# Staged expert loops written out, and the top-32 attention's mask moved from VectorE into PSUM

### Which function is being tuned?

```python
# L0 feed-forward: 16 experts of width 256, each takes its 128 best tokens, plus one shared expert
# L1 feed-forward: 8 experts of width 256, top 2 with a capacity
# L3 feed-forward: 8 experts of width 128, dense
gate = jax.nn.softmax(jnp.einsum('bsd,de->bse', x, Wg) + bg, axis=-1)
h = jax.nn.relu(jnp.einsum('bsd,edh->bseh', x, W1) + b1)
y = jnp.einsum('bseh,eho->bseo', h, W2) + b2
out = jnp.einsum('bse,bseo->bso', gate, y)

# L3 cross-attention: 4 heads of width 32, only the 32 best of 6404 scores of each row count
scores = jnp.einsum('bthd,bghd->bhtg', Q, K) / np.sqrt(DH)
topv, topi = jax.lax.top_k(scores, K_TOP)          # K_TOP = 32
probs = jax.nn.softmax(topv, axis=-1)
attn = jnp.zeros_like(scores).at[bi, hi, ti, topi].set(probs)
c_t = jnp.einsum('btg,bgd->btd', attn.mean(axis=1), V)

# L1 and L2 cross-attention: plain softmax attention over the context, 8 and 16 heads of width 64
```

### What was edited?

Four things. (1) `expert_sum` has no hardware loop and no staged copy of the weights: every expert is written out, weights are read where they were loaded, in several loads with a semaphore each, and the output matmuls of an expert's half come two units after its last hidden unit, among the next units. In l0f seven units run while the router still works. (2) In l3s, for heads 0 to 2, ScalarE makes relu(-1e25 * score) in bf16, TensorE subtracts it from the score in PSUM by a matmul with minus the identity, and the exponential is taken after that; VectorE's multiplication by (score >= 0) stays in the last head only. The values lag 3 tiles behind the scores instead of 2, the interleaving has another rhythm, and the threshold has three f16 parts. (3) Only head 0's 15 projections come before its first pass; the other 58 are interleaved with it. (4) In l1x and l2x, VectorE takes every second tile of the last unit's sums.

```diff
@@ wide_attention (l1x, l2x, l3a) @@
     by_vector = lambda i: 0 < i < nkt - 1 and i % (2 * RUN if nkt > 8 else RUN) == 0
-    first_vec = min(i for i in range(nkt) if by_vector(i))
-
-    vector_tile = [by_vector(k % nkt) or (k // nkt == U - 1 and nkt > 8 and nkt // 2 < k % nkt < nkt - 1 and k % 2 == 1)
-                   for k in range(n_exp)]
+
+    shared = lambda u: u == U - 1 and nkt > 8
+    vector_tile = [i % 2 == 1 and i < nkt - 1 if shared(u) else by_vector(i) for u in range(U) for i in range(nkt)]
...
                         pr, to = PR[:, k % NP_, :], acc[:, u % 2, 2, :]
-                        if i == first_vec:
@@ expert_sum (l0f, l1f, l3f) @@
     cols = (2 if glu else 1) * F + FC * D
-    uses = 2 * FC
+    uses, LAG = 2 * FC, 2
+    n_units = E * uses
+    lots = [(0, 1)] + [(a, min(a + 4, E)) for a in range(1, E, 4)]
+    lot_of = lambda e: next(i for i, (a, b) in enumerate(lots) if a <= e < b)
+
+    def outputs_due(v):
+
+        for e in range(E):
+            for hf in range(2):
+                at = e * uses + (hf + 1) * FC - 1 + LAG
+                if at == v or (v == n_units - 1 and at > v):
+                    yield e, hf
+
...
-        loaded, staged, used = ph.sem("loaded"), ph.sem("staged"), ph.sem("used")
+        loaded, b_loaded = [ph.sem(f"loaded{i}") for i in range(len(lots))], ph.sem("b_loaded")
...
-                eng.dma_start(w_all[:, :, :], weights).then_inc(loaded, 16)
+                    eng.dma_start(b1_all[:, :], biases).then_inc(b_loaded, 16)
+                for i, (a, b) in enumerate(lots):
+                    eng.dma_start(w_all[:, a:b, :], weights[:, a:b, :]).then_inc(loaded[i], 16)
 
             @block.gpsimd
             def _(eng):
-                eng.sem_inc(used, 1)
                 r["gpsimd"](eng)
-                eng.wait_ge(loaded, 16 * n_load)
-                with eng.Fori(0, E) as e:
-                    eng.wait_ge(used, e + 1)
-                    eng.tensor_copy(w_s[:, :], w_all[:, e, :]).then_inc(staged, 1)
-                    if biases is not None:
-                        eng.tensor_copy(b1_s[:, :], b1_all[:, bass.ds(e, 1)]).then_inc(staged, 1)
 
             @block.tensor
             def _(eng):
-                r["tensor"](eng)
-                with eng.Fori(0, E) as e:
-                    eng.wait_ge(staged, n_load * e + n_load)
-                    u = 0
-                    for hf in range(2):
+
+                def unit(v):
+                    e, u = divmod(v, uses)
+                    hf, c = divmod(u, FC)
+                    if u == 0:
+                        eng.wait_ge(loaded[lot_of(e)], 16)
+                    if v >= 2:
+                        eng.wait_ge(hid_ready, v - 1)
+                    for k in range(2 if glu else 1):
+                        o = k * F + c * P
+                        mm = eng.matmul(gu[:, v % 2, k, :], w_all[:, e, o:o + P],
+                                        env.XT[:, hf * BANK:(hf + 1) * BANK], start=True, stop=True)
+                    mm.then_inc(gu_full, 1)
+
+                def output(e, hf):
+                    eng.wait_ge(hid_ready, e * uses + (hf + 1) * FC)
+                    if e > 0:
+                        eng.wait_ge(y_done, 8 * (e - 1) + 4 * hf + 4)
+                    for q in range(4):
                         for c in range(FC):
-                            if u >= 2:
-                                eng.wait_ge(hid_ready, e * uses + u - 1)
-                            for k in range(2 if glu else 1):
-                                mm = eng.matmul(gu[:, u % 2, k, :], w_s[:, k * F + c * P:k * F + (c + 1) * P],
-                                                env.XT[:, hf * BANK:(hf + 1) * BANK], start=True, stop=True)
-                            mm.then_inc(gu_full, 1)
-                            u += 1
-                    for hf in range(2):
-                        eng.wait_ge(hid_ready, e * uses + (hf + 1) * FC)
-
-                        for q in range(4):
-                            for c in range(FC):
-                                mm = eng.matmul(yo[:, hf, q * P:(q + 1) * P], hid[:, hf, c, q * P:(q + 1) * P],
-                                                w_s[:, cols - FC * D + c * D:cols - FC * D + (c + 1) * D],
-                                                start=(c == 0), stop=(c == FC - 1))
-                        mm.then_inc(y_full, 1)
-                    eng.wait_ge(y_done, 8 * e + 8)
-                    eng.sem_inc(used, 1)
+                            o = cols - FC * D + c * D
+                            mm = eng.matmul(yo[:, hf, q * P:(q + 1) * P], hid[:, hf, c, q * P:(q + 1) * P],
+                                            w_all[:, e, o:o + D], start=(c == 0), stop=(c == FC - 1))
+                    mm.then_inc(y_full, 1)
+
+                def steps():
+                    for v in range(n_units):
+                        unit(v)
+                        for e, hf in outputs_due(v):
+                            output(e, hf)
+                        yield
+
+                aside = steps()
+                r["tensor"](eng, aside, early)
+                for _ in aside:
+                    pass
...
+                def add(e, hf):
+                    eng.wait_ge(y_full, 2 * e + hf + 1)
+                    if e > 0:
+                        eng.wait_ge(y_done, 8 * (e - 1) + 4 * hf + 4)
+                    for q in range(4):
+                        tt = hf * 4 + q
+                        x = env.X[:, tt, :]
+                        eng.scalar_tensor_tensor(x, yo[:, hf, q * P:(q + 1) * P], r["w"][:, tt, e:e + 1],
+                                                 x, ALU.mult, ALU.add).then_inc(y_done, 1)
+
+                def steps():
+                    for v in range(n_units):
+                        e, u = divmod(v, uses)
+                        hf, c = divmod(u, FC)
+                        if v == early:
+                            for w in range(early):
+                                for e_, hf_ in outputs_due(w):
+                                    add(e_, hf_)
                         if glu:
-                            if u >= 2:
-                                eng.wait_ge(hid_ready, e * uses + u - 1)
-                            eng.activation(act[:, u % 2, :], gu[:, u % 2, 0, :], ACT.Gelu).then_inc(act_ready, 1)
-                        else:
-                            eng.activation(hid[:, u // FC, u % FC, :], gu[:, u % 2, 0, :], ACT.Relu,
-                                           bias=b1_s[:, 0:1]).then_inc(hid_ready, 1)
-                norm_scalar(ph, eng, n)
-
-            @block.vector
-            def _(eng):
-                chain = Chain(eng, vec)
-                r["vector"](eng, chain)
+                            eng.wait_ge(act_ready, v + 1)
+                            if e > 0:
+                                eng.wait_ge(y_full, 2 * (e - 1) + hf + 1)
+                            eng.tensor_tensor(hid[:, hf, c, :], act[:, v % 2, :], gu[:, v % 2, 1, :],
+                                              ALU.mult).then_inc(hid_ready, 1)
+                        if v >= early:
+                            for e_, hf_ in outputs_due(v):
+                                add(e_, hf_)
+                        yield
+
+                aside = steps()
+                r["vector"](eng, chain, aside, early)
                 eng.wait_ge(w_ready, 1)
-                with eng.Fori(0, E) as e:
-                    if glu:
-                        for u in range(uses):
-                            eng.wait_ge(act_ready, e * uses + u + 1)
-                            eng.tensor_tensor(hid[:, u // FC, u % FC, :], act[:, u % 2, :], gu[:, u % 2, 1, :],
-                                              ALU.mult).then_inc(hid_ready, 1)
-                    for hf in range(2):
-                        eng.wait_ge(y_full, 2 * e + hf + 1)
-                        for q in range(4):
-                            tt = hf * 4 + q
-                            x = env.X[:, tt, :]
-                            eng.scalar_tensor_tensor(x, yo[:, hf, q * P:(q + 1) * P], r["w"][:, tt, bass.ds(e, 1)], x,
-                                                     ALU.mult, ALU.add).then_inc(y_done, 1)
-                    eng.wait_ge(y_done, 8 * e + 8)
+                for _ in aside:
+                    pass
+                eng.wait_ge(y_done, 8 * E)
@@ router of l0f @@
+            for _ in range(n_aside):
+                next(aside)
...
-            for _ in range(cap // 8):
+            for turn in range(cap // 8):
+
+                if turn % 2 == 0 and 0 < turn // 2 <= n_aside:
+                    next(aside)
                 chain.did(eng.max(m8[:, :], wT[:, :]))
                 chain.settle()
                 chain.did(eng.match_replace(wT[:, :], m8[:, :], wT[:, :], -1.0))
...
-    expert_sum(env, "l0f", E + 1, 256, True, router, t["l0f_w"])
+    expert_sum(env, "l0f", E + 1, 256, True, router, t["l0f_w"], early=7)
```

(171 more changed lines are left out.)

43 lines of the change are left out of this document (23 added, 20 removed).

### What did one profiled run look like?

How to read it: one execution, slowest core, us unless ns; L and a number is a source line. 1 busy time by engine, 2 the same in 40 slices (tenths; PEclk the granted TensorE clock), 3 DMA queues, 4 the chain that set the end, 5 groups by cost and what they waited for, 6 DMA issues and landing times. The chain is left out here.

```text
span 8256.9 us, 110776 instructions
## 1 busy us (share of the span) xinstructions
PE 7085.1 (86%) x38895; PEld 3121.9 (38%) x38895; DVE 5368.8 (65%) x8319; ACT 3438.1 (42%) x5970; POOL 3058.7 (37%) x2426
## 2 busy tenths in 40 slices
PE   7998899999678799999697999999999956676855
PEld 6786222222243343443322434443344321222344
DVE  4554888888434466666474666666666667888744
ACT  2332577777322244444253444444444421222421
POOL 1110000000000188888102888888888932000000
PEclk9998899999797899999898999999999977788956
DMA  1000000000000111010001110111011000000000
GB/s 34 2 2 9 10 9 8 7 9 4 33 1 10 28 30 43 14 42 1 20 7 28 30 43 17 41 30 43 27 30 38 5 11 3 1 0 0 0 4 12
DMA packets 64501, 141.19 MB, mean 17 GB/s; under 512 B 18265, under 2 KB 33057, under 8 KB 59394
## 3 DMA queue, kind: packets, MB, share of 16 engines
q1 hardware_dynamic: 63586, 134.00, 6.3%
q10 hardware_dynamic: 384, 0.39, 0.0%
HBM read 77.88 MB, written 33.95 MB: 14 GB/s over the span
## 5 line engine op out<-in xcount | busy, mean ns | idle before, releaser
L1043 POOL TENSOR_TENSOR l2x_acc<-l2x_acc,l2x_PR 128x512 f32<-128x512 f32 (+1 forms) x1430 | 1840.1, 1320 | 248.5 <-ACT l2x_PR L1282 243.7
L1282 ACT ACTIVATE l2x_PR<-l2x_ring_b 128x512 f32<-128x512 f32 x1632 | 910.6, 598 | 1040.9 <-PE l2x_ring_b L1155 1032.8
L1369 DVE TENSOR_REDUCE l2x_mx<-l2x_ring_a 128x1 f32<-128x1024 f32 x768 | 907.1, 1219 | 352.6 <-PE l2x_ring_a L1112 337.4
L1747 ACT ACTIVATE l0xs_PR<-l0xs_ring_b 128x512 f32<-128x512 f32 x1632 | 886.2, 596 | 436.5 <-PE l0xs_ring_b L1656 430.9
L1779 DVE TENSOR_REDUCE l0xs_mx<-l0xs_ring_a 128x1 f32<-128x1024 f32 x768 | 906.3, 1220 | 237.1 <-PE l0xs_ring_a L1627 231.2
L1043 POOL TENSOR_TENSOR l1x_acc<-l1x_acc,l1x_PR 128x512 f32<-128x512 f32 x710 | 914.4, 1322 | 120.6 <-ACT l1x_PR L1282 118.4
L1166 PE MATMUL l2x_oacc<-l2x_PR,l2x_V 128*64 128x512 f32 x3264 | 780.8, 603 | 0.0
L1282 ACT ACTIVATE l1x_PR<-l1x_ring_b 128x512 f32<-128x512 f32 x816 | 453.6, 598 | 542.8 <-PE l1x_ring_b L1155 538.8
L1155 PE MATMUL l2x_ring_b<-l2x_qb,l2x_kb_ones 66*128 66x512 f16 x1632 | 622.0, 381 | 0.0
L1154 PE MATMUL l2x_ring_b<-l2x_qa,l2x_ka 128*128 128x512 f16 x1632 | 621.0, 381 | 0.4 <-ACT l2x_PR L1282 0.4
L2456 POOL COPY l0f_w_s<-l0f_w_all 128x768 f32 x17 | 14.0, 822 | 1634.3 <-DMA l0f_w_all<-in_l0f_w 1391.9
(11 more groups left out here) (809 smaller groups left out, 11686.8 us busy)
## 6 DMA issues: line engine op xcount, KB each, us to landing
l2x_ka<-l2x_k_parts SPq DMA_DIRECT2D x28, 816.0 KB
l2x_k_parts<-l2x_stage SPq DMA_DIRECT2D x84, 256.0 KB
l2x_kb_ones<-l2x_k_parts SPq DMA_DIRECT2D x14, 816.0 KB
l1x_ka<-l1x_k_parts SPq DMA_DIRECT2D x12, 816.0 KB
l1x_k_parts<-l1x_stage SPq DMA_DIRECT2D x36, 256.0 KB
l0f_w_all<-in_l0f_w SPq DMA_DIRECT2D x1, 6528.0 KB, 18.3
l1x_kb_ones<-l1x_k_parts SPq DMA_DIRECT2D x6, 816.0 KB
l1x_ka<-l1x_stage SPq DMA_DIRECT2D x24, 128.0 KB
```

The costliest lines, as they stand in the source:

```text
L1043: eng.tensor_tensor(to, to, pr, ALU.add).then_inc(summed, 1)
L1282: eng.activation(PR[:, k % NP_, :], ring_b[:, k % RB, :], ACT.Exp, scale=scale).then_inc(e_ready, 1)
L1369: eng.tensor_reduce(m[:, tt, c:c + 1], slot[:, :], AX.X, ALU.max).then_inc(a_free, 1)
L1747: eng.activation(PR[:, k % NP_, :], ring_b[:, k % RB, :], ACT.Exp, scale=scale).then_inc(e_ready, 1)
```

### How long did it take before?

| what | value |
|---|---|
| median of 3 runs | 8262.72 us (8261.99 to 8287.6) |
| the profiled execution's own time | 8258.71 us |
| span of the profile | 8256.9 us |
| granted TensorE clock, mean | 0.911 |
| PE busy | 7085.1 us (86%) |
| DVE busy | 5368.8 us (65%) |
| ACT busy | 3438.1 us (42%) |
| POOL busy | 3058.7 us (37%) |

### What did the forecast say?

Stages run one after another, so gains add; VectorE bounds a turn of l3s's loop, TensorE a close second. 126 + 42 + 5 + 37 + 18 + 24 + 10 + 1 = 263 us saved, so 8000 us, range 7950 to 8075.

### Faster or slower?

Run time went down by 2.5%.

| | before | after |
|---|---|---|
| median of 4 runs | 8274.96 us (8261.99 to 8287.6) | 8066.04 us (8056.42 to 8077.32) |
| ratio to before | | 0.9748, 95% interval 0.9722 to 0.9774 |
| span of the profile | 8256.9 us | 8071.6 us |
| granted TensorE clock, mean | 0.911 | 0.918 |
| PE busy | 7085.1 us | 7124.5 us |

A forecast was written before the change was run, and what follows sets the result against it.

The forecast's parts named there:

- The loop over heads: l3s's loop over heads: 174 us per turn, 42 saved, times three 126, with VectorE's multiplications taken out of three heads.
- stall each other now and then: l3s's loop: VectorE and TensorE share a two-slot ring; with stalls a turn was estimated at 174 us, TensorE needing about 156.
- The clock as a danger: l3s's loop: TensorE clock 0.51 makes a turn 306 us, kernel about 8396 us; chance of slower 0.02.
- The projections: Ahead of l3s's first pass, about 84 us: interleaved, waits on ScalarE are hidden, VectorE's work stays; 42 us saved.
- The last head: Last head of l3s: gains perhaps 5 us by the longer lag.
- The expert loops: l0f, l1f, l3f: written out, most TensorE idle time goes; 37, 18 and 24 us, about 10 more for seven units.
- The seven units: Units beside l0f's router: about 10 us more saved.
- The shared last sums: Shared sums: give about 1 us.

### Why the forecast of 8000 us held only within its range

The kernel became 209 us faster by the medians. The causes, by stretches of the profile: the expert loops written out gave 107 us (measured with nothing else changed), the top-32 attention l3s about 87, the shared sums about 13.

The time, 8066 us, lies in the range of 7950 to 8075, and it was forecast faster. The total hides errors in both directions, and the largest term was the one most wrong. That the range held is in part luck: the other terms gave 30 us more than forecast, and without these the time would have been about 8096.

Below, a turn is one pass of l3s's loop over heads: the second pass of one head, in 102 tiles of 128x512, beside the first pass of the next, in 8 row tiles of 128 tokens. A row tile needs 13 first-pass scores from TensorE; `ring_a`, with two slots in PSUM, hands them to VectorE.

**The loop over heads: forecast 126 us saved, measured 66.** The three turns took 212.8, 221.9 and 221.9 us and take 194.5, 198.6 and 198.0. The forecast took VectorE for the limit, removed its multiplications (69 us per turn by their records; VectorE's busy time fell by 56, from 197.0 to 140.8), found TensorE close behind with 156 us, and allowed for stalls that would leave 174 us per turn. The step that failed is that allowance: "stall each other now and then" was given 18 us above TensorE's 156, and 42 were measured. Every 13 tiles VectorE spends 7 us on the best 40 of a row tile, and in that time TensorE's queue stops at the third first-pass score, with the second-pass tiles behind it: 8 waits in a turn, 17.7 us. With the 13 scores given out over 8 tiles instead of 10, a turn fell from 198 to 178 us, with the same instructions on every engine, and the kernel to 0.9664 of the one before. That is nearly the forecast turn, so the missing gain was in the order of issue and not in the added matmuls. (The forecast counted a turn before as 216 us, by a window that leaves out some 6 us of its 221.9; so its saving of 42 stands beside the 44 of this kernel.)

**The mask's move alone gives nothing, and the new interleaving alone costs time.** The forecast gave the whole gain of a turn to the mask's move and did not price the new interleaving. The old interleaving spreads the first-pass scores evenly over the second-pass tiles; the new one gives the 13 scores of a row tile out over 10 of 13 tiles and then pauses. Four kernels tell the two apart (us per turn, third of three):

| | old interleaving | new interleaving |
|---|---|---|
| mask on VectorE | 221.9 | 237.7 |
| mask in PSUM | 221.9 | 198.0 |

The two kernels of the left column stand still for different reasons. With the mask on VectorE, VectorE is the limit, 1.39 us per tile and 7 per row tile: 25.6 us on average from one row tile to the next. TensorE waits for a mask while VectorE works on the best 40, and longer with the pause in the scores. The kernel before, then the same with the new interleaving alone (who waited, for whom, us in total in one turn, times, longest):

```profile
PE l3s_oacc L3345 <- DVE l3s_PR L3524: 42.8, 7, 7.1
```

```profile
PE l3s_oacc L3358 <- DVE l3s_PR L3537: 57.3, 9, 7.4
```

With the mask in PSUM and the old interleaving, VectorE is busy 143 of 222 us, but TensorE needs 1.51 us per tile with its score, with one more matmul in it, then waits 4.7 of VectorE's 7 us at a full ring_a (37.9 us in 8 waits), and starts again with matmuls of 0.63 instead of 0.38 us: 25.9 us on average. Only with a pause in the scores can TensorE use those 7 us, and only with the mask off VectorE does it have tiles that do not need VectorE. That is the main cause of what l3s gained. That the two values of the left column agree to 0.1 us is a coincidence of these sizes. Two things go with the mask in PSUM in the lower row and were not tried alone: the values lag three tiles behind the scores instead of two, and the threshold has a third part. The two mixed kernels ran once each; their turns are read from the traces.

The clock takes part. In the kernel before, after such a wait (start and duration in us, engine, instruction, and the wait before it in brackets):

```profile
7390.36 0.58 DVE L3446 MAX8 l3s_top<-l3s_cand 128x8 f32<-128x400 f32 x1
...
7392.60 0.61 PE L3317 MATMUL l3s_ring_a<-l3s_ka,l3s_qa 128*128 x1 [7.80 <-DVE l3s_cand L3459]
7393.00 0.63 PE L3337 MATMUL l3s_ring_b<-l3s_qa,l3s_ka 128*128 x1
...
7395.56 0.63 PE L3337 MATMUL l3s_ring_b<-l3s_qa,l3s_ka 128*128 x1
...
7397.62 0.38 PE L3337 MATMUL l3s_ring_b<-l3s_qa,l3s_ka 128*128 x1
```

After 7.8 us of waiting the same matmul takes 0.63 instead of 0.38 us for some 4 us: the lower of TensorE's two clocks, 1.2 instead of 2.4 GHz. The changed kernel's waits are shorter, 2.06 to 2.10 us, and the first matmul after one takes 0.39 to 0.43. But after four of the seven that lie between 7185 and 7345 us the matmuls take 0.63 within 2.6 us, for some 3 us. One of the four:

```profile
7284.02 0.39 PE L3400 MATMUL l3s_ring_a<-l3s_ka,l3s_qa 128*128 x1 [2.07 <-DVE l3s_cand L3583]
...
7286.07 0.63 PE L3400 MATMUL l3s_ring_a<-l3s_ka,l3s_qa 128*128 x1
...
7289.16 0.38 PE L3423 MATMUL l3s_ring_b<-l3s_qa,l3s_ka 128*128 x1
```

In those four cases it is 23.4 us from one row tile to the next, in the other three 21.7, and with the scores given out over 8 tiles always 20.1 or 20.2. So of the 21 us that this rhythm saves per turn, about 7 are the clock that no longer falls and the rest is the waiting itself. The granted clock of a turn is 0.83 before, 0.90 after and 0.95 with the scores given out over 8 tiles. The Trainium skill, "TensorE: Matmul & The Clock Gate", section "HAM oscillation — how this bites in real kernels", describes this pattern of waiting and starting again at the lower clock; this case's trace agrees for the wait of 7.8 us, while after the waits of 2.1 us the first matmul was still at full clock and the fall, where it came, mostly came later. The held second-pass tile is seen in the traces too; the Trainium skill, "PSUM — Partial Sum Buffer", section "Engine vs sequencer instructions", says that matmuls start and complete in program order, and by that rule a score without a free slot stops everything behind it.

**The clock as a danger: did not come.** The forecast's way to a slower end was a clock near 0.51 in the loop. Over a turn it was 0.90. In l3s 0.50 was the mean only in the 34 us of head 0's projections and for some 10 us between two turns.

**The projections: forecast 42 us saved, measured 17.** VectorE's own work stayed, as forecast, but the stretch did not come down to it: VectorE is busy 175.9 of 199.3 us, and the 15 projections before it take 33.7 us at a clock of 0.50. Putting all projections first again cost 22 us.

**The last head: forecast 5 us, measured 4.** From the last thresholds to the last copy of the output 123.3 us before (7716.2 to 7839.5), 119.5 after.

**The expert loops: forecast 89 us, measured 107.** The mechanism was right: with the copy and the wait for the last addition gone, TensorE is busy 164.0 of 164.0 us in l0f, against 195.5 of 235.0. Singly: l0f 47 forecast, 65 measured; l1f 18 and about 22; l3f 24 and 21. The mis-sized term is l0f's. An expert takes 10.4 us instead of 13.7 (by the starts of ScalarE's activations); over the 68 hidden units (four per expert) that is 51 us, where 37 were forecast. The seven units that now run beside the router take 18 more out of the loop, which begins 4 us later, where 10 in all were forecast. With the new loops alone in the kernel before, the same three stretches were 107 us shorter.

**The shared last sums: forecast 1 us, measured about 13.** Over the nine kernels, those with the new sums have l1x at 1153.8 to 1157.3 us, those with the old ones at 1161.5 to 1164.1; l2x with l2f is at 2303.7 to 2308.5 against 2309.9 to 2314.7. The forecast counted only the wait in front of the last combination. In the last unit TensorE had another, before the output matmul of the unit ahead; the kernel before and then the changed one, waits in the last 75 us of l1x:

```profile
PE l1x_ring_a L1175 <- issue: 13.7, 1, 13.7
```

```profile
PE l1x_ring_a L1174 <- issue: 5.3, 1, 5.3
```

The record does not name what this wait was for, so it goes with the gain and is not shown to be its cause. The edit of the sums was not tried alone.

**Not forecast, and not settled: l1a.** Its code is unchanged, and it took 280.1 us before and 299.3 after. The difference is in the clock of one window; the kernel before, then the changed one (window, length, busy time and count of TensorE, its weight loads, VectorE, ScalarE and GpSimd, then the clock):

```profile
2560.00:2640.00 80.00, 76.22 (x458) 29.85 (x456) 33.53 (x47) 31.91 (x67) 0.00 (x0) 0.85 0.03 6
```

```profile
2500.00:2580.00 80.00, 78.33 (x374) 25.65 (x372) 29.17 (x40) 25.21 (x54) 0.00 (x0) 0.60 0.03 6
```

Over the nine profiles l1a took 280.1, 280.2 and 294.3 us in kernels with the old expert loops and 274.2 to 311.9 in those with the new ones. Three of the latter, with the same code up to the end of l1a (the changed kernel, that with the 13 scores over 8 tiles, and that with an earlier end of the first pass besides), took 299.3, 311.9 and 274.2. So it moves by itself, by up to 38 us; whether the denser loop ahead of it shifts the mean is left open. The medians of before and after carry the same uncertainty.

**The sum.** Measured: 66 + 17 + 4 for l3s, 107 for the expert loops and 13 for the sums are 207 us, against 209 by the medians. The two profiles differ by less, 185 us, since l1a (19 us) and the part ahead of l0f (5 us) went the other way in them; so the agreement with the medians is closer than these data can vouch for. The sum forecast was 263: 86 too much in l3s, 30 too little in the rest.

### What carries over to other kernels?

When two streams of work share two in-order engines, find the one long stretch in which one engine frees nothing, and give the other engine enough independent work at just that place in its queue; here, taking work off the busier engine gave nothing until that was done (221.9 us per turn with 54 us less work on VectorE), and doing it too sparsely gave half (198 instead of 178). Size such a term as the stall per period times the number of periods, not as an allowance on top of busy times: here 8 waits of 2.2 us, and some 7 us at the lower clock that came with them, are about the 24 us by which the forecast turn was missed. And try an interaction in both halves: here one half alone was worth nothing and the other alone cost 15 us per turn.

### What did the runs show of the hardware?

A matmul of 128x512 in f16 or bf16 has a record of 0.38 us but follows the one before it by 0.21 us at full clock (7300.89 and 7301.11 us in the changed kernel), so the added matmul costs 0.21 us of TensorE's time per tile, little over half of its record. `max` over 128 f32 in PSUM has a record of 0.28 us, and twelve in a row take 2.47, 0.21 each. VectorE's multiplication has a record of 0.68 us, but 102 fewer per turn took 56 us off its busy time, 0.55 each. After a wait of 7.8 us TensorE's matmuls ran at half the clock for some 4 us; after seven waits of 2.1 us they fell to it four times, for some 3 us, which cost 1.7 us each time. The same unchanged stage, l1a, was seen at 274 to 312 us in nine profiles; in two of them the granted clock of its middle 80 us was 0.85 (280 us in all) and 0.60 (299 us).
